# First dispatch's router and shared expert: plain fp32 products of 512 columns in place of high and low parts

## The edit

In the first dispatch alone (f == 0 in the code), ScalarE copies the transposed tile to an fp32 buffer in place of an fp32r high part. VectorE no longer makes the tile's low part. The router multiplies by the raw fp32 router weights, with 8 output columns a product in place of 16 and one product in place of two, so that one addition on VectorE replaces two. Gate and up of the shared expert are each one fp32 product of 512 columns in place of three fp32r ones, with weights loaded into a buffer of their own. The shared expert's high and low weights, which the second dispatch still needs, are made after batch 0 in place of ahead of it, from a second load of 256 KB. Down products, the second dispatch and the slot stages are as before.

```diff
+        xT_raw = [a.rearrange("p s d -> p (s d)") for a in (xn[0], xn[1], phi_k[0], v_sb[0])]
+        shared_raw = phi_q[0]
...
-            sp.dma_start(w_raw[0][:], w_experts[0, :, 0:2 * INNER]).then_inc(w_loaded[0], 16)
+            sp.dma_start(shared_raw[:], w_experts[0, :, 0:2 * INNER]).then_inc(shared_loaded, 16)
...
+            sp.dma_start(w_raw[0][:], w_experts[0, :, 0:2 * INNER]).then_inc(w_loaded[0], 16)
...
-                act.activation(xT_of(item)[0][:], tr_bank[:], ACT.Copy).then_inc(xT_hi_done, 1)
+                to = xT_raw[t % XT_RING] if (kind, f) == (FFN, 0) else xT_of(item)[0][:]
+                act.activation(to, tr_bank[:], ACT.Copy).then_inc(xT_hi_done, 1)
...
                 high((FFN, f, 0))
-                split_high(0)
...
-                        if 1 <= t < EXPERTS:
+                        if t < EXPERTS:
                             split_high(t)
...
-                wait_count(pe, xT_lo_done, TR[item])
+                if (kind, f) == (FFN, 0):
+                    wait_count(pe, xT_hi_done, TR[item])
+                else:
+                    wait_count(pe, xT_lo_done, LOW[item])
...
+                    if f == 0:
+                        last = pe.matmul(route_bank[:, (i + j) * ROUTED:(i + j + 1) * ROUTED], xT_raw[t % XT_RING][:, s],
+                                         router_raw[:], start=True, stop=True)
+                        continue
...
+                if n < tiles:
+                    pe.matmul(g_bank[k][:], shared_raw[:, g], xT_raw[par], start=True, stop=True)
+                    pe.matmul(u_bank[k][:], shared_raw[:, u], xT_raw[par], start=True, stop=True).then_inc(gu_psum, 1)
+                    return
                 three(g_bank[k][:], (w[:, 0, g], w[:, 1, g]), xs)
                 three(u_bank[k][:], (w[:, 0, u], w[:, 1, u]), xs).then_inc(gu_psum, 1)
...
-                pe.wait_ge(split_lo, SPLIT_ROUTER)
+                pe.wait_ge(router_loaded, 32)
                 router(f, 0)
-                pe.wait_ge(split_lo, split_expert(0))
+                pe.wait_ge(shared_loaded, 16)
...
+                    if f == 0 and step == 0:
+                        dve.wait_ge(logits_psum, batch_no(f, b) + 1)
+                        dve.tensor_tensor(grid(z), logits, by_expert(bias_b[:]), ALU.add).then_inc(route_step, LOGITS_READ)
+                    if f == 0 and step < LOGITS_READ:
+                        continue
...
-                low((FFN, f, 0))
-                split_low(0)
...
-                    if ahead:
-                        low((FFN, f, ahead[0]))
...
-                    if len(ahead) > 1:
-                        low((FFN, f, ahead[1]))
...
-                        if 1 <= t < EXPERTS:
+                        if t < EXPERTS:
                             split_low(t)
```

More of the change, by code:

```diff
@@ L66 @@
 TR = {item: m for m, item in enumerate(TRANSPOSED)}
+SPLIT = [item for item in TRANSPOSED if item[:2] != (FFN, 0)]
+LOW = {item: m for m, item in enumerate(SPLIT)}
 ROUTE_STEPS = 26
@@ L283, in macaron @@
         router_loaded, attn_loaded, down_loaded = sem("router_loaded"), sem("attn_loaded"), sem("down_loaded")
+        shared_loaded = sem("shared_loaded")
         w_loaded = sems(2, "w_loaded")
@@ L879, in router @@
                 i = (t - BATCHES[f][b][0]) * SUB
-                pe.wait_ge(xT_lo_done, TR[(FFN, f, t)] + 1)
+                if f == 0:
+                    pe.wait_ge(xT_hi_done, TR[(FFN, f, t)] + 1)
+                else:
+                    pe.wait_ge(xT_lo_done, LOW[(FFN, f, t)] + 1)
                 if i == 0 and batch_no(f, b) > 0:
@@ L1047, in project @@
                 if h_ == 0:
-                    pe.wait_ge(xT_lo_done, TR[(ATTN, 1, t)] + 1)
+                    pe.wait_ge(xT_lo_done, LOW[(ATTN, 1, t)] + 1)
                     wait_count(pe, v_done, 2 * t)
@@ L1259, in by_expert @@
                     return a.unsqueeze(1).to_broadcast(one)
-                logits = route_bank[:, 0:2 * n * ROUTED].rearrange("p (s e) -> p s e", e=2 * ROUTED)
+                parts = 2 if f else 1
+                logits = route_bank[:, 0:parts * n * ROUTED].rearrange("p (s e) -> p s e", e=parts * ROUTED)
                 rank_ap = ranks_at[f][:, 0:(n + 1) * ROUTED]
                 for step in range(first, last):
+                    if f == 0 and step == 0:
[3 more added lines that the diff above has]
+                        continue
                     if step > 0:
```

## What the kernel has to compute

```python
def ffn(x):                      # x is layernorm(tokens): 8192 x 128
    shared = (silu(x @ shared_gate.T) * (x @ shared_up.T)) @ shared_down.T    # inner width 256
    probs = sigmoid(x @ router_w.T + routing_bias)                            # 8 experts
    scores, indices = top_k(probs, 2)
    scores = scores / scores.sum(-1)
    ...                          # each token's two experts, weighted by the scores
    return shared + combined
x = x + 0.5 * ffn(layernorm(x))
x = x + attention(layernorm(x))
x = x + 0.5 * ffn(layernorm(x))
```

## Baseline

| what | before |
|---|---|
| median of 3 runs | 805.89 us |
| the profiled execution's own time | 801.31 us |
| its span in the profile | 799.5 us |
| TensorE busy over the span | 680.3 us (85%) |
| VectorE busy | 569.8 us (71%) |
| GpSimd busy | 533.6 us (67%) |
| scatter to HBM in both dispatches (L607), 256 issues | 248.6 us busy, 971 ns each |
| the 128 issues of the first dispatch | first at 24.5 us, last at 196.7 us |
| fp32r products of the first shared expert | 192, of 512 columns |
| router products of the first dispatch | 128, of 16 columns |

### One profiled run, no edit

One profiled execution on the slowest core, in us unless ns is written; L12 is line 12 of the kernel. 1 busy time (PEld: TensorE's weight loads), 2 busy tenths in 40 slices (PEclk: granted clock), 3 DMA queues, 4 the chain that ended last, 5 costly groups with the idle time before them and its releaser, 6 DMA issues. The chain is left out here.

```text
span 799.5 us, 17783 instructions
## 1 busy us (share of the span) xinstructions
PE 680.3 (85%) x5133; PEld 637.6 (80%) x5133; DVE 569.8 (71%) x1878; ACT 474.2 (59%) x874; POOL 533.6 (67%) x564
## 2 busy tenths in 40 slices
PE   7574979771899999997889989999778999999990
PEld 6463868661899999997768878888667999999990
DVE  7778787871455787877489898899875455777662
ACT  4353553341467777786667567776424577777760
POOL 1457777777777777776157566777774577777772
PEclk9778789987899999999899899999979999999995
DMA  9312221151544565543013111111332534766645
GB/s 282 121 49 79 78 67 54 52 147 54 158 130 134 150 182 158 160 151 96 1 31 97 35 41 42 48 44 48 88 104 81 148 99 137 219 214 199 180 147 167
DMA packets 63338, 89.41 MB, mean 112 GB/s; under 512 B 13194, under 2 KB 43788, under 8 KB 63244
## 3 DMA queue, kind: packets, MB, share of 16 engines
q1 hardware_dynamic: 46348, 53.37, 23.8%
q0 software_dynamic: 16896, 34.90, 13.0%
HBM read 46.10 MB, written 42.12 MB: 110 GB/s over the span
## 5 line engine op out<-in xcount | busy, mean ns | idle before, releaser
L607 POOL DMA_INDIRECT x_rows<-send,send_to x256 | 248.6, 971 | 133.9 <-issue 71.6
L619 POOL DMA_INDIRECT y_rows<-send,y_to x272 | 264.8, 973 | 99.9 <-issue 73.4
L1634 DVE TENSOR_TENSOR h<-silu_g,u_bank 128x512 f32<-128x512 f32 x136 | 93.5, 687 | 114.3 <-ACT silu_g L755 106.4
L730 ACT ACTIVATE slot_gu<-w_gu 128x1024 fp32r x130 | 137.8, 1060 | 36.6 <-issue 36.5
L1012 PE MATMUL y_bank<-w_dn,h 128*128 x1088 | 143.6, 275 | 0.1
L1012 PEld LDWEIGHTS y_bank<-w_dn,h 128*128 128x128 f32 x1088 | 133.1, 192 | 0.3 <-issue 0.3
L854 PE MATMUL g_bank<-xT_hi,slot_gu 128*128 128x256 f32 x260 | 85.7, 330 | 8.9 <-DVE xT_lo L1625 8.3
L927 PEld LDWEIGHTS y_bank<-w_dn,h 128*128 128x128 f32 x512 | 69.0, 211 | 23.3 <-issue 20.7
L927 PE MATMUL y_bank<-w_dn,h 128*128 128x128 f32 x512 | 69.7, 295 | 19.1 <-DVE x L1231 19.1
L755 ACT ACTIVATE silu_g<-g_bank 128x512 f32<-128x512 f32 x136 | 78.8, 579 | 11.0 <-PE g_bank L856 10.8
L674 ACT ACTIVATE send<-x,shift,rstd 128x128 f32<-128x128 f32 x128 | 52.6, 482 | 37.8 <-DVE shift L1193 26.1
(11 more groups left out here) (269 smaller groups left out, 1623.7 us busy)
## 6 DMA issues: line engine op xcount, KB each, us to landing
send<-x_rows SPq DMA_DIRECT2D x130, 130.0 KB
y_pair<-y_rows SPq DMA_DIRECT2D x32, 512.0 KB
y_rows<-send,y_to POOLq DMA_INDIRECT x272
x<-x_in SPq DMA_DIRECT2D x16, 256.0 KB, 6.3
x_rows<-send,send_to POOLq DMA_INDIRECT x256
out<-x SPq DMA_DIRECT2D x16, 256.0 KB
w_raw<-w_experts SPq DMA_DIRECT2D x15, 256.0 KB, 3.2
x_rows<-pad SPq DMA_DIRECT2D x16, 130.0 KB, 2.5
```

The costliest lines, as they stand in the source:

```text
L607: pool.indirect_dma_start(x_rows, bass.IndirectOffsetOnAxis(ap=send_to[b % SEND_TO_RING][:, w, k:k + 1], axis=0), send[ring_of(f, t)][:, w ...
L619: pool.indirect_dma_start(y_rows, bass.IndirectOffsetOnAxis(ap=y_to[k][:, j:j + 1], axis=0), y_out[f][k][:, j, :], None).then_inc(y_sent[k ...
L730: act.activation(slot_gu[n % 2][:].rearrange("p a n -> p (a n)"), w_gu[:, bass.ds(e, 1)].rearrange("p e a n -> p (e a n)").bitcast(F32), A ...
L1634: dve.tensor_tensor(h[par][0][:], silu_g[par][:], u_bank[par][:], ALU.mult).then_inc(slot_h_done, 1)
```

## Measured

The kernel now needs 0.8% more time.

The changed kernel took 809.15 us, the median of 21 runs (805.79 to 814.05), beside 803.18 us for the kernel before in as many runs (796.96 to 810.42): ratio 1.008, 95% interval 1.0057 to 1.0103. That is about 6 us slower. The kernel before had stood at 805.89 us as the median of 3 runs; over 21 it is 2.7 us less. Beside the experiments the changed kernel was run twice more: ratio 1.0026 (1.0001 to 1.0051) on one chip, 1.0064 (1.0025 to 1.0102) on another.

The account below looks back on a forecast made before the run. GpSimd's scatters were taken to bound the first dispatch from the third batch on; plus 2.2 us for products and minus 1.4 us for low parts were summed to about plus 0.6 us, giving 806.4 us, range 802.6 to 808.4 us.

Parts of the forecast that it names:

- The end of the kernel moves by as much as the third batch becomes ready earlier or later: First dispatch: GpSimd's scatters bind from the third batch on, first sent at 55.09 us, so its shift moves the kernel's end equally.
- with the same 800 us around it: Rest of the kernel: everything outside the predicted shift of about plus 0.6 us keeps its time.
- An fp32 product of 512 columns takes about 0.88 us at the higher clock: Gate and up on TensorE: a product is two records of up to 0.44 us each, if records grow with their columns.
- The strongest way to the other side: Gate and up: fp32 records stream like fp32r, 0.48 us a product, kernel ends at 802 us; faster at all had chance 0.30.
- A tile's four products cost 0.6 to 0.8 us more on the path of each of three batches, 2.2 us: Gate and up of the first three batches: longer fp32 products lie on the path, plus 2.2 us together.
- Minus 0.7 us for the low part ahead of the first router: Start of the first dispatch: dropping the low part ahead of the first router saves 0.7 us.
- Minus 0.69 us for one later low part: First dispatch: dropping one later low part in front of the next normalisation saves 0.69 us; other later ones lie in waits.

## Afterwards

### Why the prediction was wrong

The forecast was 806.4 us from 805.89, likeliest no change, with a range to 808.4 us. Measured were 809.15 us beside 803.18, a loss of 0.8% where 0.06% was forecast; run twice more it lost 0.3% and 0.6%.

**The main cause.** The loss has two parts. Three traces of the changed kernel and three traces that start the same way as the kernel before (two of it, and one with the fp32 form only from tile 4 on) differ by these means: TensorE resumes after the last scatter at 204.69 us against 203.24 (1.45 us later), the third addition of the attention stage to x comes at 410.90 against 406.05 (4.85 us later), and the kernel ends at 804.0 against 799.1 us (4.9 us later). So 1.5 us come from the first dispatch, where the fp32 products of the first three batches lie on the path. Another 0.7 us are added until the first attention addition (386.72 against 384.56); there TensorE, on resuming, stayed at 1.2 GHz for 5.9 to 6.1 us in place of 3.3 to 3.4. And 2.7 us, more than half, arise between the first and the third attention addition, which the change does not touch: there TensorE's clock falls to 1.2 GHz from about 395 to 402 us or longer, where it stayed at 2.4 GHz in the three others, and the stretch takes 23.7 to 24.5 us in place of 21.5. Behind it nothing more is lost in the mean. Against the two traces of the kernel before alone, without the third, whose execution was a fast one for its kernel, the end is 3.9 us later in place of 4.9, and the other differences stay within 0.2 us of those above. In the runs it is the lower end that is lost: of 115 runs of the kernel before 44 took less than 802 us, of 43 runs of the changed kernel none.

**"The end of the kernel moves by as much as the third batch becomes ready earlier or later": this is the step that failed.** The part up to TensorE's resumption held: from the third batch's first scatter to the last one GpSimd took 141.67 us after 141.66. What failed is that all behind would only be shifted, "with the same 800 us around it". In the kernel before, with nothing changed but idle work that held up the third batch by 4.1 us, the time rose by 0.07% (-0.19 to 0.33%), where a pure shift is 0.51%. With a delay of 1.9 us it rose by 0.43% (0.12 to 0.74%), which a pure shift would allow, but the trace shows more than one: the stretch between the additions took 24.4 us, and with the longer delay 25.1 us, in place of 21.5. So the same instructions in the same order did not keep their time when they were displaced. That TensorE's clock falls at other places is what the traces show with it; how the displacement brings it about is argued, not shown.

**An fp32 product of 512 columns takes about 0.88 us at the higher clock: right.** It measured 0.86 us, and 1.70 at the lower. The page "FP8 and Floating Point Precision" of the Trainium skill, section "TensorE Precision Notes", counts four passes of the array for a true fp32 product. The trace agrees: 0.86 us is 3.7 times the 0.23 us of one fp32r product. The strongest way to the other side, that a record would stream at the fp32r price and the kernel end at 802 us, is ruled out by this.

**A tile's four products cost 0.6 to 0.8 us more on the path of each of three batches, 2.2 us: right in kind, somewhat too much in the mean.** In the first trace of each kernel, from the first gate product to what follows up, tile 0 took 5.53 us after 4.18, tile 1 4.48 after 3.90, tile 2 4.92 after 4.38: 2.5 us together. But this depends on where the clock is low, and the working priced the products at the higher clock alone, where four cost 0.6 us more (3.44 after 2.8); at the lower four cost 1.6 us more (6.8 after 5.2). Tile 0 took 5.53, 3.44 and 4.57 us in three traces of the changed kernel. Nine traces tell it in the mean: four with fp32 products in the first tiles (three of the changed kernel, one with the fp32 form in tiles 0 to 3 alone) and five with high and low parts there (two of the kernel before, one with the fp32 form from tile 4 on, two with idle work on GpSimd). Between these groups the three tiles together cost 1.7 us more (15.1 after 13.4).

**Minus 0.7 us for the low part ahead of the first router: right in kind, 0.2 us in the first pair and 0.5 us in the mean.** From the first transpose to the first gate product it took 4.02 us after 4.25; over the same nine traces 3.87 after 4.36. In the first trace of the changed kernel TensorE's clock had already fallen, and the router's eight fp32 records took 1.85 us:

```profile
12.79 1.85 PE L898 MATMUL route_bank<-router_raw,xn 128*128 128x8 f32 x8 [0.78 <-ACT xn L653]
```

In another trace of the same kernel the clock stayed high there, the same stretch took 3.54 us, the full 0.7 us less than before, and the first scatter came at 22.93 us in place of 26.03. Stretches of that trace (busy time, then clock):

```profile
13.00:15.00 2.00, 1.39 (x9) 1.00 1.10 347
15.00:17.00 2.00, 2.00 (x6) 1.00 1.11 349
17.00:19.00 2.00, 1.97 (x16) 1.00 1.10 349
```

**Minus 0.69 us for one later low part: partly.** From the second batch's row tails to the transposes of tile 4 it took 6.78 us after 7.32. From the end of tile 1's gate and up to the start of tile 2's the gain is 0.4 us (11.70 after 12.11), and from tile 0's to tile 1's 0.1 us is lost (10.22 after 10.09); both differences are the same to 0.02 us in the mean of the nine traces. In the first pair the sum is 2.5 - 0.2 - 0.4 + 0.1, 2.0 us, and the first input landing 0.4 us later (6.87 us after 6.46) makes up the 2.39 us by which the third batch came later. In the mean of the nine traces it is 1.7 - 0.5 - 0.4 + 0.1, a little under 1.0 us. The forecast's own terms, 2.2 and minus 1.4, add up to 0.8 us and not to the 0.6 us that it states. So the sum for the first dispatch was about right, and what the forecast put at nothing is what comes behind it, some 3.4 us of the 4.9.

**What stays open.** Why the clock falls in the attention stage in one kernel and not in the other is not shown. It is not the fp32 products: with gate and up back in fp32r products the stretch still took 24.8 and 25.1 us, in one of these traces although the third batch came at 55.64 us, as early as ever. It is not a late third batch alone either, for the same reason. The traces point at where the work stands against the clock's earlier change. TensorE's clock is at 1.2 GHz around the first attention addition in all eleven traces, and rises 2.8 to 3.1 us after it in the three that have no second fall, but 0.8 to 2.1 us or 3.3 to 4.1 us after it in the eight that have one, while TensorE's pause in between ends 7.0 to 7.2 us after the addition in every one. So work that comes 1.5 us later may meet the clock's changes at another place, and work that is not late may too. That fits all eleven, but it was found in them afterwards and no run set this distance by itself. That taking the products back regained the whole loss on one chip (0.9978, 0.9953 to 1.0003, beside 1.0026 for the changed kernel) and nothing on another (1.0066 beside 1.0064) fits a loss that lies for the larger part in where the clock falls; whether chip or chance decides it was not tried. The page "TensorE: Matmul & The Clock Gate" of the Trainium skill, section "What's actually happening", says that the array's clock is set by how busy it has been of late. The traces agree as far as they go: the fall at 395 us follows a pause of 2.9 us. But the pause is there in the kernel before too, 2.6 us long, without a fall. With eleven traces, chance in which kernel meets which placement can't be excluded for any single one.

### What to carry to other kernels

Before high and low parts are replaced by fp32 products, price both at the width that is used: here one fp32 product of 512 columns took 0.86 us against 0.70 us for three fp32r ones, so the change bought time of VectorE with time of TensorE, and at the start TensorE's lay on the path. Price them at both clocks: four products cost 0.6 us more at 2.4 GHz and 1.6 us more at 1.2 GHz. Where TensorE pauses often and its clock moves between two levels, a forecast of "shifted, else the same" needs a range of several microseconds: here the unchanged kernel alone spread from 797 to 811 us. And one pair of traces does not split a loss of under 1%; in the first pair the third batch was 2.4 us later in the changed kernel, in a second pair 0.6 us earlier (56.01 us beside 56.64).

### What the runs showed of the hardware

TensorE's clock at the very start is not fixed by the program: in three traces of the changed kernel the first scatter came at 26.03, 22.93 and 24.48 us, and in the earliest the clock held 2.4 GHz through all of tile 0's work on TensorE, where the others had stretches at 1.2 GHz. Two traces of one kernel can agree to 0.01 us in a stretch of 21.49 us in which the clock stays high, while the same stretch took 24.43 us in the kernel that was held up by 1.9 us ahead of it. In all eleven traces the time of this stretch went with how long after its start the clock rose from 1.2 GHz: 2.8 to 3.1 us in the three that then kept 2.4 GHz, 0.8 to 2.1 or 3.3 to 4.1 us in the eight where it fell again. And fp32 records of 8 output columns are no cheaper to step than fp32r ones of 16: eight of them took 1.04 us from the first start to the last end at the higher clock, where the eight fp32r records took 1.05 us (19.50 to 20.55 us) before.
